# Moving each burst of values products between the even and the odd half of a step's turns

### Which function is being tuned?

```python
x = layernorm(x + (adj @ x) @ W0 + b0)
q, k, v = (x @ Wq + bq), (x @ Wk + bk), (x @ Wv + bv)      # split into 8 heads of 32
scores = einsum('bqhd,bkhd->bhqk', q, k) / sqrt(32)
scores = scores + (1 - adj) * -1e9
out = einsum('bhqk,bkhd->bqhd', softmax(scores), v)
x = layernorm(x + out @ Wo + bo)
```

### What was edited?

The turns of a step become two calls, one for each half, and the burst of a step is called between them. The wait for the exponential stands in the first call. The transposes of the reciprocals and the first half of an output projection, which stood ahead of the burst, now stand behind it. No instruction is added or taken away.

```diff
-                def turn(i):
-                    pe.wait_ge(probs_ready, at(b, STEPS, i + 1))
-                    for half, kind in enumerate(("even", "odd")):
-                        wait_ring(kind, i)
-                        for t in range(TPH):
-                            kt = half * TPH + t
-                            ins = pe.transpose(psum[:, ring_bank(kind, i), t * P:(t + 1) * P],
-                                               probs[:, i % 2, kt * P:(kt + 1) * P], ident[:])
-                        ins.then_inc(turned, 1)
+                def turn(i, half, kind):
+                    if half == 0:
+                        pe.wait_ge(probs_ready, at(b, STEPS, i + 1))
+                    wait_ring(kind, i)
+                    for t in range(TPH):
+                        kt = half * TPH + t
+                        ins = pe.transpose(psum[:, ring_bank(kind, i), t * P:(t + 1) * P],
+                                           probs[:, i % 2, kt * P:(kt + 1) * P], ident[:])
+                    ins.then_inc(turned, 1)
...
                     if i >= T_LAG:
-                        turn(i - T_LAG)
+                        turn(i - T_LAG, 0, "even")
+                    if i >= AV_LAG and (i - AV_LAG) % BURST_STEPS == 0:
+                        attend((i - AV_LAG) // HG, (i - AV_LAG) % HG // BURST_STEPS)
+                    if i >= T_LAG:
+                        turn(i - T_LAG, 1, "odd")
                     if i >= R_LAG and (i - R_LAG) % HG == 0:
                         turn_recip((i - R_LAG) // HG)
                     if i >= W_LAG + HG * (SETS - NT) and (i - W_LAG) % HG == 0:
                         project((i - W_LAG) // HG - (SETS - NT), range(0, DC // 2))
-                    if i >= AV_LAG and (i - AV_LAG) % BURST_STEPS == 0:
-                        attend((i - AV_LAG) // HG, (i - AV_LAG) % HG // BURST_STEPS)
```

### What does the profiler show before the change?

The page is one execution under the profiler, slowest core; times in us unless marked ns, Lnnn a source line. Parts: engine busy times, 40 slices in busy tenths (PEclk is TensorE's granted clock), DMA queues, the critical chain, the costliest instruction groups (busy, mean ns, idle before and its releaser), DMA issues.

```text
span 1495.0 us, 40096 instructions
## 1 busy us (share of the span) xinstructions
PE 1453.1 (97%) x15936; PEld 1221.5 (82%) x15936; DVE 1161.0 (78%) x2425; ACT 1091.4 (73%) x2001; POOL 341.6 (23%) x522
## 2 busy tenths in 40 slices
PE   7999999999999999999999999999999999999997
PEld 6888888788887888888888888888788878887886
DVE  5644436888788878888788878887788688878887
ACT  4221211898788977998699869986898689878986
POOL 5232341211132114201421042114211331123110
PEclk9999999999999999999999999999999999999999
DMA  6111322800081007200630054003500270017000
GB/s 214 57 57 59 110 84 65 218 2 2 10 206 42 2 2 189 67 2 2 165 91 2 2 136 120 3 2 110 146 2 2 63 194 2 2 32 196 2 2 29
DMA packets 71217, 100.67 MB, mean 67 GB/s; under 512 B 10624, under 2 KB 53248, under 8 KB 71040
## 3 DMA queue, kind: packets, MB, share of 16 engines
q1 hardware_dynamic: 65664, 87.19, 21.2%
q0 software_dynamic: 5376, 11.02, 2.8%
HBM read 31.07 MB, written 16.78 MB: 32 GB/s over the span
## 4 chain that ended last, share of the span: by engine, by line
PE 77%; issue 11%; POOL 6%; ACT 3%; DVE 2%; DMA 1%; SPq 0%; POOLq 0%; DVEq 0%
PE psum L1131 26%; PE psum L1106 18%; PE psum L1152 16%; PE psum L1064 6%; PE psum L1073 6%; POOL x_lo L206 2%; PE psum L422 2%; POOL h L755 2%; ACT probs L835 2%; POOL xin L211 1%; PE psum L1138 1%; PE psum L1041 1%; DMA mask<-in_adj 1%; DVE psum L915 1%; PE psum L395 1%
## 5 line engine op out<-in xcount | busy, mean ns | idle before, releaser
L915 DVE CUSTOM_DVE_ANT_0 psum<-psum,mask 128x1024 f32<-128x1024 f32 x512 | 628.4, 1227 | 125.2 <-issue 117.3
L835 ACT ACTIVATE probs<-psum,far 128x1024 f32<-128x1024 f32 x512 | 572.4, 1118 | 64.7 <-DVE far L915 58.0
L1131 PE MATMUL psum<-ident,probs 128*128 128x128 f32 x4096 | 533.8, 273 | 0.5
L1131 PEld LDWEIGHTS psum<-ident,probs 128*128 128x128 f32 x4096 | 474.0, 141 | 68.9 <-issue 20.5
L1106 PE MATMUL psum<-k_parts,q_parts 96*128 96x512 f32 x1024 | 365.4, 438 | 11.3 <-ACT probs L835 6.9
L821 ACT ACTIVATE probsT<-psum 128x512 f32<-128x512 f32 x512 | 304.5, 595 | 34.3 <-PE psum L1131 32.0
L1152 PE MATMUL psum<-probsT,v 128*32 128x128 f32 x8192 | 277.0, 276 | 3.1 <-ACT probsT L828 3.1
L929 DVE COPY probsT<-psum 128x512 f32<-128x512 f32 x384 | 259.9, 677 | 0.3 <-PE psum L1131 0.3
L1152 PEld LDWEIGHTS psum<-probsT,v 128*32 128x32 f32 x8192 | 208.5, 110 | 46.1 <-issue 44.9
L1106 PEld LDWEIGHTS psum<-k_parts,q_parts 96*128 96x128 f32 x1024 | 154.9, 190 | 71.0 <-issue 58.4
L737 POOL TENSOR_TENSOR recip_wide<-recip,ones 128x128 f32<-128x128 f32 x128 | 51.1, 399 | 643.2 <-DVE recip L934 643.2
(11 more groups left out here) (97 smaller groups left out, 1614.5 us busy)
## 6 DMA issues: line engine op xcount, KB each, us to landing
q_parts<-probsT SPq DMA_DIRECT2D x192, 64.0 KB, 2.4
q_parts<-q_staged SPq DMA_DIRECT2D x96, 128.0 KB, 3.1
k_parts<-x SPq DMA_DIRECT2D x96, 128.0 KB, 2.9
k_parts<-probsT POOLq DMA_DIRECT2D x168, 64.0 KB, 2.6
xin<-in_x SPq DMA_DIRECT2D x8, 1024.0 KB, 6.4
x_rows<-h SPq DMA_DIRECT2D x8, 1024.0 KB, 8.5
x<-x_rows SPq DMA_DIRECT2D x8, 1024.0 KB, 7.3
h<-x_rows SPq DMA_DIRECT2D x8, 1024.0 KB, 6.2
```

The costliest lines, as they stand in the source:

```text
L835: act.activation(probs[:, i % 2], slot(i), ACT.Exp, bias=far[:, i:i + 1], scale=-1.0, accum_out=sums[:, i // HG, i % HG:i % HG + 1]).then_ ...
L915: dve.tensor_tensor_reduce(slot(i), slot(i), mask[:, i // HG % NT, :], 1.0, FAR, ALU.add, ALU.min, far[:, i:i + 1]).then_inc(masked, 1)
L1131: ins = pe.transpose(psum[:, ring_bank(kind, i), t * P:(t + 1) * P], probs[:, i % 2, kt * P:(kt + 1) * P], ident[:])
```

### What were the times without the change?

| | |
|---|---|
| time, median of 3 runs | 1497.95 us (1495.84 to 1503.66) |
| the profiled execution | 1496.88 us, span 1495.0 us |
| TensorE matmul busy | 1453.1 us (97%) |
| TensorE weight load busy | 1221.5 us (82%) |
| VectorE busy | 1161.0 us (78%) |
| ScalarE busy | 1091.4 us (73%) |
| GpSimd busy | 341.6 us (23%) |
| turns (L1131), TensorE busy | 533.8 us |
| scores (L1106), TensorE busy | 365.4 us |
| values products (L1152), TensorE busy | 277.0 us |
| granted TensorE clock | 0.997 |

### What was expected?

TensorE was taken to bound the attention loop, with ScalarE close behind. A loss of 0.24 us in each of 120 groups makes 29 us, taken as 26 us, from 1498 us to 1524 us, range 1505 to 1540.

### What happened to the run time?

The kernel now needs 1.5% more time.

The changed kernel takes 1520.65 us (median; 1520.15 to 1520.76), the kernel before 1500.7 us in the four runs beside it (1495.84 to 1503.66), and 1499.97 us in 16 runs taken with the experiments. So the loss is some 20 us by the medians, 1.3%; the ratio measured over the runs is 1.0154, with a 95% interval of 1.013 to 1.0178. The profiled span goes from 1495.0 to 1518.9 us, at a granted clock of 0.999, where it was 0.997: the clock is not what makes it longer.

The account below looks back on a forecast made before the run.

Parts of the forecast that it names:

- The sign and the slack: Even steps of attention: odd turns end at 656.27 instead of 655.12, scores come 0.07 us late; slower by over 0.5%, chance 0.82.
- The loop's length: Even score, even turns, burst, odd turns and exponential form a loop of about 4.06 us; the pair shown takes 3.99 us.
- One price for all sets: Each group of four steps in attention loses 0.24 us; 120 such groups in eight batches make 29 us.
- The 3 us taken off: From 29 us to 26 us, for a few groups where other work between the steps hides the loss.
- The case for no loss: Shorter handovers and earlier transpose ends keep the loop under 3.95 us; time stays at 1498 us; within 0.5%, chance 0.14.
- The two handovers: Odd turns' end (656.27) to exponential start (near 656.31), and exponential's end to next even scores, estimated at 0.06 us.

### Why was the prediction right, and where its sizes were off?

**The cause.** The change makes the kernel slower because the exponentials have only two buffers. ScalarE may write the exponential of step i only when TensorE has transposed ("turned") both halves of step i - 2 out of that buffer, and TensorE now runs a burst, half of a set's products with the values, of 1.01 us before the second half. The next even scores wait for the exponential. This loop of even scores, even turns, burst, odd turns and exponential is longer than the pair of steps was. With a third buffer in the changed kernel from step 20 of each batch on, the sets (four heads of one query tile) behind it went from 8.30 to 7.86 us where they have no output projection, those ahead of it stayed at 8.31 us, and the kernel took 1494.86 us in place of 1520.65 us. The same buffer in the kernel before left it at 1499.2 us, so the buffer gives back what the change took and is no gain of its own.

The Trainium skill, Perfetto Trace Analysis, section Optimization Strategy, says that a gap which repeats on the engine that should be saturated can mean too few buffers. The trace agrees: TensorE's weight loads for scores waited for the exponential 80 times, 24.6 us in all, against 28 times and 11.5 us before the change, and with a third buffer from step 20 on the loss is gone.

**The sign and the slack: right.** The prediction said that the odd turns would end about 1.1 us later, that the exponential had just over 1 us of room for that and the scores 0.15 us behind it. In the trace of the changed kernel the turns end an idle time ahead of the exponential 232 times, 93.0 us in all, where they did so once before.

**The loop's length: a little too short.** The loop of two steps was put at 4.06 us for both pairs of a set. Measured in one set were 4.12 and 4.16 us, against 3.99 and 3.89 us before. The handover from the odd turns to the exponential was taken as 0.04 us and is 0.10 us. In the pair of the first burst, the burst also waits for the output of the set before, a wait that the prediction left out; it starts 0.56 us after its even turns, 0.03 us later than the other burst. That wait alone is not what costs: the changed kernel with the third buffer has it too, 102 times and 19.7 us in all, with no loss. The loss of a set without projection is 0.40 us (over the 40 such sets in the middle of the eight batches), not 0.24 us.

**One price for all sets: wrong, and it hid the other error.** The prediction multiplied 0.24 us by 120 groups of four steps and took off 3 us for other work. A set with an output projection took 0.7 us longer before (8.61 us, against 7.90 us without one), and most of the loop's delay disappears behind it. The even scores of one such set, in the kernel before and then in the changed one:

```profile
674.72 0.30 PEld L1106 LDWEIGHTS psum<-k_parts,q_parts 96*128 96x128 f32 x2
...
678.96 0.30 PEld L1106 LDWEIGHTS psum<-k_parts,q_parts 96*128 96x128 f32 x2
...
683.32 0.30 PEld L1106 LDWEIGHTS psum<-k_parts,q_parts 96*128 96x128 f32 x2
```

```profile
690.95 0.30 PEld L1106 LDWEIGHTS psum<-k_parts,q_parts 96*128 96x128 f32 x2
...
695.18 0.31 PEld L1106 LDWEIGHTS psum<-k_parts,q_parts 96*128 96x128 f32 x2
...
699.67 0.30 PEld L1106 LDWEIGHTS psum<-k_parts,q_parts 96*128 96x128 f32 x2
```

The first pair goes from 4.24 to 4.23 us and the second from 4.36 to 4.49 us: 0.12 us for the set, half of the price that was put on it. Too little for 40 plain sets (+16.0 us) and too much for 40 with a projection (+4.7 us) made a sum of 26 us close to the 24.1 us between the two traces, and this closeness is luck. The 3 us taken off had no row behind them; what the traces show in their place is a wait for GpSimd, once in a batch, that shrank from 7.9 to 3.7 us and so hid 4.2 us. By the medians the loss is 20.0 us, or 20.7 us against the 16 runs of the kernel before (1499.97 us), so the forecast loss was 5 to 6 us too high; the traced run of the kernel before, at 1496.88 us, is one of its faster ones.

**The case for no loss: it did not come.** It needed a loop under 3.95 us. The two handovers were 0.10 and 0.05 us, together longer than the estimated 0.04 and 0.06 us, and the loop took 4.12 us.

**A rival that the page suggests falls.** By the busy times the change would be a cost of TensorE itself: its busy time rose by 26.1 us (1453.1 to 1479.2) and that of the turns by 53 us. But with the third buffer in the changed kernel the turns are busy for 585.3 us still, TensorE as a whole for 1456.0 us, and the loss is gone. The Trainium skill, Trainium Kernel Development and Optimization, section Performance Expectations, calls matmul busy time a bad metric for how close a kernel is to roofline, "because matmuls are pipelined". The traces here agree: the share of matmul busy time is 97% of the span before and after the change, although the changed kernel takes longer for the same 15936 matmuls.

**What else the diff moves does nothing.** It also puts the transposes of the reciprocals and the first half of a projection behind the burst. But in the kernel's loop the bursts stand in even steps and these two in odd steps, so none of them changes places with a burst.

### What carries over to other kernels?

Before moving a block of work ahead of the last reader of a buffer, find who waits for that reader and how long the loop through it becomes: here 1.01 us of burst lengthened a loop that had 0.15 us of room at its end, and a wait that showed once, for 0.3 us, in the trace of before became the one that sets the pace. If the block is to stay there, one more buffer takes the loop apart, as it did here. Price a delay separately for each kind of iteration: it cost 0.40 us in sets without a projection and 0.12 us in sets with one. Look also at waits elsewhere that differ between the traces: one for GpSimd was 4.2 us shorter in the changed kernel and hid as much of the loss.

### What did the runs show of the hardware that was not expected?

- Turns of 8 transposes in one run take 1.04 us of busy time, and in two halves around a burst 0.60 and 0.66 us. These 0.22 us at each of 240 bursts are the 53 us of busy time above. They are not time lost: with a third buffer the turns stay at 585.3 us, and TensorE as a whole is busy for 1456.0 us, 2.9 us more than before the change.
- The handover from TensorE's second half of turns to the exponential was 0.10 us by modelled ends; that from the read of the sum to the next scores' weight load 0.05 us.
- Moving only the first or only the second of a set's two bursts costs more in the 40 sets with a projection (5.8 or 6.3 us) than moving both (4.7 us). With the first alone, a wait of the odd turns for VectorE stands in all but the first of the five such sets of each batch and in the last set (40 times, 11.2 us); why the second alone costs more stays open.
